# Graph attention on one core: row turns, reciprocals and chunk ends moved by a slot or two, and another order of work in the decoder

**Profile.** How to read it: one execution, slowest core, us unless ns; L and a number is a source line. 1 busy time by engine, 2 the same in 40 slices (tenths; PEclk the granted TensorE clock), 3 DMA queues, 4 the chain that set the end, 5 groups by cost and what they waited for, 6 DMA issues and landing times.

```text
span 2316.0 us, 41156 instructions
## 1 busy us (share of the span) xinstructions
PE 2036.3 (88%) x16242; PEld 1845.8 (80%) x16242; DVE 1930.9 (83%) x2385; ACT 1894.1 (82%) x2581; POOL 364.7 (16%) x711
## 2 busy tenths in 40 slices
PE   5675588989999999989999998998999989999997
PEld 3665477888888888878888888888888878888885
DVE  7798899988898989888898898798889888898442
ACT  2898466988898888878889888898888878888884
POOL 2000012111111211121112112111121121112000
PEclk8655698999999999999999999999999999999997
DMA  4000000000000000000000000000000000000000
GB/s 107 1 1 2 1 1 1 1 1 2 1 1 2 1 2 1 2 1 2 1 2 1 1 1 2 1 1 1 3 1 1 3 1 1 1 10 1 12 24 18
DMA packets 20513, 12.81 MB, mean 6 GB/s; under 512 B 4123, under 2 KB 19698, under 8 KB 20314
## 3 DMA queue, kind: packets, MB, share of 16 engines
q1 hardware_dynamic: 14308, 7.84, 1.3%
q10 hardware_dynamic: 5782, 1.87, 0.5%
q0 software_dynamic: 224, 0.40, 0.1%
HBM read 6.90 MB, written 3.20 MB: 4 GB/s over the span
## 4 chain that ended last, share of the span: by engine, by line
PE 33%; issue 23%; DVE 15%; ACT 13%; POOL 6%; DVEq 0%; POOLq 0%; ACTq 0%
PE psum L1978 21%; DVE ring L1823 7%; DVE largest L1799 6%; ACT psum L2135 6%; PE psum L1959 5%; ACT ring L2142 4%; PE psum L1929 2%; DVE peak L1807 2%; PE psum L1894 2%; POOL node_major L1707 1%; ACT dst_rows L2109 1%; PE psum L1879 1%; POOL dst_cols L1744 1%; POOL held_sums L1700 1%; PE psum L1946 1%
## 5 line engine op out<-in xcount | busy, mean ns | idle before, releaser
L1978 PE MATMUL psum<-hidden,ring 125*125 125x129 f32 x11250 | 1510.1, 281 | 32.7 <-ACT held_sums L2159 22.3
L1978 PEld LDWEIGHTS psum<-hidden,ring 125*125 125x125 f32 x11250 | 1354.9, 191 | 109.6 <-issue 45.3
L1823 DVE SCALAR_TENSOR_TENSOR ring<-psum,counts 125x625 f32<-125x625 f32 x1125 | 867.8, 804 | 301.8 <-PE psum L1959 296.7
L2135 ACT ACTIVATE psum<-drop_row,al_drop 125x625 f32<-125x625 f32 x1125 | 851.3, 784 | 247.7 <-DVE ring L1823 244.5
L1799 DVE SCALAR_TENSOR_TENSOR largest<-counts,al_tiny,largest 125x625 f32<-125x625 int8 (+2 forms) x640 | 848.3, 1327 | 4.9
L2142 ACT ACTIVATE ring<-ring 125x1250 f32<-125x1250 f32 x563 | 694.8, 1234 | 0.9 <-DVE ring L1823 0.8
L1959 PE MATMUL psum<-dst_rows,src_rows 125*125 125x512 bf16 x2250 | 497.8, 303 | 37.9 <-ACT psum L2135 35.8
L1959 PEld LDWEIGHTS psum<-dst_rows,src_rows 125*125 125x125 bf16 x2250 | 272.0, 138 | 60.1 <-ACT psum L2135 45.1
L429 PE MATMUL psum<-code_hot,lane_hot 128*125 128x100 bf16 x784 | 102.7, 312 | 43.0 <-DVE code_hot L373 43.0
L1707 POOL TENSOR_TENSOR node_major<-held_sums,denom 125x640 f32<-125x640 f32 x45 | 75.8, 1684 | 407.2 <-DVE denom L1836 407.2
L429 PEld LDWEIGHTS psum<-code_hot,lane_hot 128*125 128x125 bf16 x784 | 95.3, 212 | 50.4 <-DVE code_hot L373 50.4
(11 more groups left out here) (162 smaller groups left out, 1124.3 us busy)
## 6 DMA issues: line engine op xcount, KB each, us to landing
hidden<-in_x ACTq DMA_DIRECT2D x5, 280.0 KB
windows_d<-packed SPq DMA_DIRECT2D x1, 1400.0 KB
hidden<-in_x SPq DMA_DIRECT2D x5, 280.0 KB
out<-hidden SPq DMA_DIRECT2D x5, 280.0 KB
weights<-in_L_gnn_conv_W SPq DMA_DIRECT2D x1, 576.0 KB, 6.6
att<-in_L_gnn_conv_att_src SPq DMA_DIRECT2D x1, 576.0 KB, 7.0
att<-in_L_gnn_conv_att_dst SPq DMA_DIRECT2D x1, 576.0 KB, 6.9
layer_weights<-in_L_gnn_conv_W SPq DMA_DIRECT2D x8, 64.0 KB, 1.8
```

Of the source, the lines that this page charges most:

```text
L1823: nc.vector.scalar_tensor_tensor(out=ring[0:LANES, n % RING, :], in0=bent(n), scalar=0.0, in1=counts[:, t, chunk_columns(c)], op0=ALU.min, ...
L1978: last = nc.tensor.matmul(sums(i), ring[0:LANES, n % RING, LANES * i:LANES * (i + 1)], hidden[0:LANES, l % 2, t, :], start=first and i % 3 ...
L2135: nc.scalar.activation(bent(n), drop_row[:, G % ROWS_KEPT, :], ACT.Relu, bias=al_drop[:, l % 2, t, 0:1]).then_inc(bent_ready, 1)
```

**Timings so far.**

| what | value |
|---|---|
| measured time, median of three | 2317.95 us |
| profiled execution, its own time | 2318.05 us |
| its span | 2316.0 us |
| TensorE busy | 2036.3 us (88%) |
| VectorE busy | 1930.9 us (83%) |
| ScalarE busy | 1894.1 us (82%) |
| GpSimd busy | 364.7 us (16%) |
| mean granted TensorE clock, as a share of full speed | 0.934 |

**Task.**

```python
h = relu(layernorm(x)); three dense layers with enc_W, enc_b
for i in range(9):
    g = h @ W[i]; al_s = g @ a_src[i]; al_d = g @ a_dst[i]
    e = leaky_relu(al_s[src] + al_d[dst], 0.2)
    ex = exp(e - segment_max(e, dst)[dst])
    alpha = ex / (segment_sum(ex, dst)[dst] + 1e-16)
    h = relu(segment_sum(alpha[:, None] * g[src], dst) + b[i])
h = relu(h @ dec_W[0] + dec_b[0]); h = relu(h @ dec_W[1] + dec_b[1])
return x + sigmoid(h @ dec_W[2] + dec_b[2])
```

**Patch.** It reorders GpSimd's work in `split_columns`, moves `columns` and `reciprocals` ahead of VectorE's maxima of a slot, shifts the tables of slots, groups the decoder's five products ahead of its five bias products, adds 8, 4, 4 and 4 matmuls with a matrix of zeros (125 columns of weights, 512 of data, bf16) ahead of the four stages of the last chunk, and gives that chunk's division to VectorE.

```diff
                         nc.gpsimd.tensor_tensor(early_rest[:, c, :, :], rest, early_rest[:, c, :, :], ALU.subtract).then_inc(shift_step, 1)
-                        pool.wait_ge(shift_step, at + 1)
-                        if l:
-                            pool.wait_ge(fall_ready, PARTED * (l - 1) + c + 1)
-                        nc.gpsimd.tensor_tensor(early_shift[:, c, :], early_rest[:, c, 0, :], early_rest[:, c, 1, :], ALU.add).then_inc(shift_ready, 1)
...
                     pool.wait_ge(dst_step, 4 * G + 1)
-                    if c < PARTED and first == 0:
-                        pool.wait_ge(shift_step, 2 * PARTED * l + c + 1)
+                    if c < PARTED:
+                        pool.wait_ge(shift_step, 2 * PARTED * l + (PARTED if first else 0) + c + 1)
...
                     nc.gpsimd.tensor_tensor(cols(2), rest, nothing[:, :, :], ALU.add).then_inc(dst_cols_ready, 1)
+                    if c < PARTED and first:
+                        pool.wait_ge(shift_step, at + 1)
+                        if l:
+                            pool.wait_ge(fall_ready, PARTED * (l - 1) + c + 1)
+                        nc.gpsimd.tensor_tensor(early_shift[:, c, :], early_rest[:, c, 0, :], early_rest[:, c, 1, :], ALU.add).then_inc(shift_ready, 1)
...
-                divide(LAYERS - 1, CHUNKS - 1)
...
+                    for k, g, (turn, turn_back, spread_at) in turned_at(n):
+                        if n == turn:
+                            columns(k, g)
+                    for k, c, at, when in finished_at(n, RECIPROCALS):
+                        if at == when:
+                            reciprocals(k, c)
                     for m, (at, t, a, b) in enumerate(maxima_of(l)):
                         if at == slot:
                             take_max(l, m)
...
-                    for k, g, (turn, turn_back, spread_at) in turned_at(n):
-                        if n == turn + 1:
-                            columns(k, g)
-                    for k, c, at, when in finished_at(n, RECIPROCALS):
-                        if at == when:
-                            reciprocals(k, c)
...
                 reciprocals(LAYERS - 1, CHUNKS - 1)
+                f = chunk_number(LAYERS - 1, CHUNKS - 1)
+                dve.wait_ge(denom_ready, f + 1)
+                dve.wait_ge(nodes_turned, f + CHUNKS)
+                nc.vector.tensor_tensor(node_major[:, :, :], held_sums[:, f % 2, :, 0:FEAT],
+                                        denom[:, :].rearrange("p (i o) -> p i o", o=1).broadcast_to([LANES, PER, FEAT]),
+                                        ALU.mult).then_inc(nodes_ready, 1)
                 add_x(CHUNKS - 1)
...
-                    for i in range(PER):
-                        at = psum[0:LANES, MISC + i // 4, FEAT * (i % 4):FEAT * (i % 4 + 1)]
+                    places = [psum[0:LANES, MISC + i // 4, FEAT * (i % 4):FEAT * (i % 4 + 1)] for i in range(PER)]
+                    for i, at in enumerate(places):
                         nc.tensor.matmul(at, feat_major[:, LANES * i:LANES * (i + 1)], dec_w[:, 2, :], start=i % 4 == 0, stop=False,
                                          skip_group_check=True)
+                    for at in places:
                         last = nc.tensor.matmul(at, one_row, dec_row, start=False, stop=True, skip_group_check=True)
...
-                run(finish_decoder(CHUNKS - 1))
+                last_stages = finish_decoder(CHUNKS - 1)
+                for idle in (8, 4, 4, 4):
+                    for _ in range(idle):
+                        nc.tensor.matmul(psum[0:LANES, 0, :], blank[:, 0:LANES], blank[:, :], start=True, stop=True)
+                    next(last_stages)
...
-ROW_TURNS = ((113, 118, 120), (122, 127, 129), (145, 150, 152), (153, 159, 161), (163, 169, 171), (187, 192, 194), (206, 211, 213))
+ROW_TURNS = ((114, 118, 121), (122, 127, 130), (144, 149, 152), (154, 159, 162), (164, 169, 172), (188, 193, 196), (208, 213, 216))
...
-FINISH_PE = ((53, 55, 55, 55, 56, 56, 60), (72, 74, 74, 74, 75, 75, 79), (90, 92, 92, 92, 93, 93, 97),
+FINISH_PE = ((53, 56, 56, 56, 57, 57, 62), (73, 76, 76, 76, 77, 77, 82), (92, 95, 95, 95, 96, 96, 101),
              (107, 109, 109, 109, 110, 110, 131), (133, 135, 135, 135, 136, 136, 141))
-FINISH_ACT = ((52, 55, 55, 56, 59), (71, 74, 74, 75, 78), (89, 92, 92, 93, 96), (106, 109, 109, 110, 130), (132, 135, 135, 136, 140))
-DECODER_PE = tuple((p, p + 3, p + 5, p + 7) for p in (53, 72, 90, 107))
-DECODER_ACT = tuple((p - 1, p + 1, p + 3, p + 5) for p in (53, 72, 90, 107))
-ADD_X = tuple(p + 9 for p in (53, 72, 90, 107))
-RECIPROCALS = (48, 56, 80, 105, 130)
+FINISH_ACT = ((52, 57, 57, 58, 61), (72, 77, 77, 78, 81), (91, 96, 96, 97, 100), (106, 110, 110, 111, 130), (132, 135, 135, 136, 140))
+DECODER_PE = tuple((p, p + 3, p + 5, p + 7) for p in (53, 73, 92, 107))
+DECODER_ACT = tuple((p - 1, p + 1, p + 3, p + 5) for p in (53, 73, 92, 107))
+ADD_X = tuple(p + 9 for p in (53, 73, 92, 107))
+RECIPROCALS = (48, 56, 80, 104, 129)
```

More of the change, by code:

```diff
@@ L2307 @@
 ONE, TWO, THREE, ALL = WIDE, 2 * WIDE, 3 * WIDE, NODES
[L2308 to L2313, removed]
+MAXIMA = (spaced(across(0, 0, TWO) + across(0, TWO, ALL), 59 - SLOTS, 79 - SLOTS)
+          + spaced(across(1, 0, TWO) + across(1, TWO, ALL)[0:4], 79 - SLOTS, 98 - SLOTS)
+          + spaced(across(2, 0, TWO) + across(1, TWO, ALL)[4:5] + across(2, TWO, ALL)[0:3], 98 - SLOTS, 117 - SLOTS)
+          + spaced(across(3, 0, ONE), 117 - SLOTS, 122 - SLOTS) + spaced(across(3, TWO, THREE), 122 - SLOTS, 5)
+          + spaced(across(3, ONE, TWO), 5, 11)
+          + spaced(across(4, 0, ONE), 11, 16) + spaced(across(4, ONE, TWO), 16, 23)
           + spaced(across(2, TWO, ALL)[3:5] + across(4, TWO, THREE), 23, 36)
```

**Outcome.** Run time went down by 1.8%.

The changed kernel takes 2276.3 us (median of four, 2274.87 to 2277.07) beside 2317.47 us for the kernel before on the same chip: ratio 0.9821, 95% interval 0.9804 to 0.9838. The forecast was 2290 us, range 2270 to 2308.

The account below looks back on a forecast made before the run. TensorE, VectorE and ScalarE take turns on a pair of slots and the late one sets it; the end is serial. 15 + 6 + 7 = 28 us off 2317.95 gives 2290 us, range 2270 to 2308.

Parts of the forecast that it names:

- A denominator behind a 2.17 us maximum: Layer start, chunk 4, slot 129: reciprocals ahead of the maxima bring the denominator at least 2.17 us earlier; TensorE's 2.64 us wait nearly vanishes.
- 15 us predicted: Saving counted from TensorE's waits for divided nodes, out of 19.7 us of such waits.
- all waits of this kind: TensorE's waits to turn nodes until GpSimd's division is done, 19.7 us in total, 15 counted as saved.
- The last chunk's 7 us: Tail: zeros keep TensorE at 2.4 GHz, with grouping and VectorE's division; 7.5 us, counted as 7 since zeros may outlast waits.
- about 6.6 us of clock (0.6, twice 1.2, 3.6): Last chunk at full clock: transposes lose about 0.6 us, two dense stages 1.2 each, the final twenty records 3.6.
- Columns, shift and spreads: TensorE's waits for GpSimd's columns (19.8 us) and copied rows (19.2 us) get shorter; 6 of these 39 us counted.
- The way to the other side: Later turns and spreads land rows just when needed: 1 us at five groups in nine layers, 45 us, near 2335; slower 0.04.

**Why the prediction had the direction and, for half of its terms, the wrong place or size.**

**The measured outcome and its main cause.** The forecast of 28 us less, to 2290 us, had the direction. Measured were 2276.3 us, 41.2 less than before, of which 34.6 us lie in the nine layers and 7.5 us in the tail of the profiled executions. Taken one at a time, the largest part is the place of VectorE's reciprocals, for which TensorE waits through GpSimd's division: moved ahead of the maxima, a slot earlier, and nothing else changed, the kernel took 2299.66 us for 2318.36, 18.7 us less. Next is the grouping of the decoder's products, alone 12.9 us (2304.5 for 2317.37). All the orders with the new tail, and the old slot tables, gave 33.8 us (2284.55 us). The slot tables added 7.4 us to that, while alone they save 16.3 us (2302.06 us); what the reciprocals are worth on top of the new tables was not tried. The parts alone add up to more than the whole, since a stall that one part removes is no longer there for another.

**A denominator behind a 2.17 us maximum makes TensorE wait 2.64 us: right; where it stands: wrong.** The prediction put it where a layer begins, at chunk 4 and slot 129. The times that it read belong to slots 105 to 107 of layer 5: it is chunk 3, whose reciprocals moved from slot 105 to 104. At chunk 4 TensorE waited 0.37 us, once in each odd layer. At chunk 3 the wait was 2.64 us in layers 1, 3, 5 and 7 and 1.92 us in layers 0, 2, 4 and 6. In an odd layer slot 105 opens a new pair, so the reciprocals stood behind two masks and a maximum of that pair; slot 104 belongs to the pair before.

**Its size: 15 us predicted, 18.7 us measured.** The two are near each other partly by luck, as two misses went against each other. Each stall of 2.64 us cost an odd layer 4.0 to 5.6 us, because TensorE, idle for most of 3 us, was granted 0.50 of its clock in the next 6 us. The prediction counted the wait and not the clock behind it. And it let all waits of this kind nearly vanish. With the reciprocals alone the wait in layers 0, 2, 4 and 6 only went from 1.92 to 1.67 us, because GpSimd's division, started earlier, met a maximum of VectorE and took 3.08 us for 1.25; from slot 100 to 110, layers 2, 4 and 6 gained 0.3 us each.

**The last chunk's 7 us: the time of each stage near, what gave it partly wrong.** The tail became 7.5 us shorter. The prediction laid about 6.6 us of clock (0.6, twice 1.2, 3.6) to the zeros, 0.4 us to VectorE's division and 0.5 us to the grouping. Up to the first of the twenty last records the tail lost 3.3 us, for 3.4 predicted, but it lost the same without the zeros, as the clock stayed full there anyway. The twenty records went from 7.24 to 2.64 us, 4.6 us less for 4.1 predicted. Without the zeros they take 4.92 us at half the clock, so 2.3 us of this are the grouping and 2.3 us the clock. In all, the tail is only 2.1 us longer without the zeros. That the sum came out is thus partly luck.

**The decoder's other four chunks: left out of the sum.** The same five products and five bias products are issued five times, and four times TensorE is the late engine of a layer in progress. There the grouping takes 4.06 us to 2.52 us at full clock, 6.2 us in four chunks. With the grouping alone layer 8 was 9.1 us shorter, at a mean granted clock of 1.00 for 0.98. This is the largest term that the prediction lacked; the kernel came out 14 us under the forecast.

**Columns, shift and spreads: 6 us predicted; the tables gave 7.4 us on top of the rest by the medians, the order of columns and shift nothing that shows.** The prediction let TensorE's waits for GpSimd's columns (19.8 us) and for ScalarE's copied rows (19.2 us) get shorter, and counted 6 us of them. With the new orders and the old tables none of the waits for columns was left between 300 and 2200 us, but TensorE's waits for ScalarE ahead of the subtraction grew from 28.2 to 45.0 us. With columns first and the shift last, but the old tables, the kernel was 19.6 us ahead at layer 8's first mask; with the reciprocals alone it was 20.3 us ahead. The tables cut the stretch from slot 20 to 40 in layers 1, 3, 5, 7 from 40.1, 39.2, 37.8, 40.6 us to 33.5 us each. They gave part of it back elsewhere: layers 2, 4 and 6 went from 215 to 219 us, and layer 8 took 4.9 us more than with the old tables. One row of them alone, that of the group at this stretch, gave no sure gain (ratio 0.9989, 0.9963 to 1.0015).

**The way to the other side.** The prediction's strongest case for a slower kernel was rows that land too late, 1 us in each of five groups and nine layers, 45 us in all. It did appear in part: two of TensorE's waits for ScalarE's row copies went from 6.4 to 34.5 us together. They did not make the kernel slower, and VectorE's own waits for TensorE fell from 245.8 to 204.4 us all the same.

**What to carry to other kernels.**

Put the small instruction that another engine waits for (here a reciprocal of 0.19 us) ahead of the long one that nobody waits for yet, and cost a stall of TensorE by the wait and by the half clock behind it. Look, too, at what the released engine will now run beside: the division went from 1.25 to 3.08 us. A wait that goes is not yet time gained, as the 19.8 us for GpSimd's columns show. When a line of code is issued more than once, count it at each place, also where it seems hidden: the group of products that was priced once, in the tail, ran five times. When work is issued in pairs and a loop has an odd number of steps, look at two passes in a row before you call a wait typical.

**What the runs showed of the hardware.**

Switching TensorE between weights of 128 rows and of 1 row costs time: a record follows the last after 4.06 / 20 = 0.203 us when they alternate in pairs, and after 2.52 / 20 = 0.126 us when ten of a kind stand together, at the same clock. By the single records of the trace, one follows its like after 0.108 to 0.111 us, and at a switch the first of the other kind comes after 0.197 to 0.203 us and the second after 0.211 us. A product is two records that write to the same place in PSUM, and among their like they follow each other after 0.108 us. The switch from the tenth product to the first bias product, which writes to another place, costs as much as any. So the place is not the cause. The Trainium skill, page TensorEngine Tiling (Array Packing), section Key Properties, says that a change of the tiling mode drains TensorE; no run here shows which mode the one-row products use, so the agreement is one of sign.

GpSimd's operations on 125x10 elements take 0.21 to 0.23 us as a rule and up to 2.15 us where VectorE works on a maximum of 2.17 us. In layer 7 of the kernel before, TensorE then waited 3.56 us for it:

```profile
1868.24 4.38 DVE L1799 SCALAR_TENSOR_TENSOR largest<-counts,al_tiny,largest 125x1875 f32<-125x1875 int8 x2
1868.32 2.15 POOL L1742 TENSOR_TENSOR dst_rest<-dst_rest,dst_cols 125x10 f32<-125x10 f32 x1
...
1870.55 2.15 POOL L1744 TENSOR_TENSOR dst_cols<-dst_rest,nothing 125x10 bf16<-125x10 f32 x1
...
1872.76 0.79 PE L1938 MATMUL psum<-ident_b,dst_cols 125*125 125x125 bf16 x5 [3.56 <-POOL dst_cols L1744]
```

The Trainium skill, page SBUF — State Buffer, section Who interferes with whom, says that the port pair which VectorE and GpSimd share is held for a whole instruction, also by a VectorE operation with two inputs from SBUF while GpSimd reads there, and that the other fully blocks. By that rule each GpSimd step waits out one maximum, and these rows agree: two maxima in 4.38 us, two steps of 2.15 us.

The same program can stand at two levels some 17 us apart, with TensorE's mean granted clock higher at the shorter times: with one row of the tables changed, executions took 2303 to 2308 us at a mean clock of 0.936 to 0.939, or 2322 to 2326 us at 0.926 to 0.929. What decides between the two was not found.
